# Loading the two halves of an operand from two DMA queues, in a compressed interaction network on eight cores

## The chip, the cores and the metric

The kernel runs on all 8 cores of one Trainium2 chip. The batch of 2048 rows is split, 256 rows to a core, and every core runs the same program on its own rows; nothing is exchanged. The metric is the device time in microseconds of the slowest core.

## The reference

39 embedding tables are looked up for each row of the batch, which gives `e` of shape (2048, 39, 16). Three layers of a compressed interaction network follow, then a small perceptron:

```
x0 = xk = e                                   # (batch, 39 fields, 16)
for layer, (W, b) in enumerate(params):       # W: (39, fields of xk, 128)
    z = relu(einsum('bhd,bkd,hks->bsd', x0, xk, W) + b)
    if not the last layer:
        xk = z[:, :64];  direct.append(z[:, 64:])
    else:
        direct.append(z)
h = concat([sum over d of direct, dense_ctx])  # (batch, 272)
h = relu(h @ W_top1 + b_top1)
h = relu(h @ W_top2 + b_top2)
y = h @ W_top3
```

## The kernel before, in words

**Tiles.** A core's 256 rows are worked in 16 chunks of 16 rows, so that a chunk has 16 x 16 = 256 columns (`W`, 1 KB in fp32). A layer is a sum over products of a field of x0 with a field of xk. VectorE forms the products with fields on the partitions, and TensorE multiplies them by the weights and sums them in PSUM. Layers 1 and 2 need, for each field of x0, that field's row repeated over 64 partitions. `xh` holds these copies: 128 partitions, the lower 64 with one field and the upper 64 with another, five tiles to a part (`GT`), four parts to a chunk (`PARTS`), 20 tiles in all. It has 12 slots (`SLOTS`), which is three chunks (`AHEAD`). Layer 0 uses `pair0` and `x0_three` instead, shifted copies of all 39 fields on 117 partitions, in two buffers.

**A group** is one part of one layer of one chunk. Its work goes through four engines: VectorE multiplies (`multiply`, L676) into one of five `prod` buffers; ScalarE rounds the last two or three of the five tiles to fp32r (`high`, L576, in the last part also L575 for an upper half); GpSimd subtracts that from the product (`low`, L473); TensorE sums the whole tiles (L730), the highs (L737) and, two groups later, the lows (L749, L753). Layer 0 has two groups to a chunk and no highs or lows (L719). When a layer of a chunk is summed, ScalarE applies bias and relu (L522): this gives `xk1` after layer 0 and `xk2` after layer 1, on which the next layer's products wait.

**The order of the groups** is written out in `sequence`: layer 0 of chunk 0; layer 1 of chunk 0; layer 0 of chunk 1; layer 1 of chunk 1; two parts of layer 2 of chunk 0; layer 0 of chunk 2; the other two parts; layer 1 of chunk 2; two parts of layer 2 of chunk 1; layer 0 of chunk 3; the other two; and from there layer 1 of chunk c, layer 0 of chunk c + 1, layer 2 of chunk c - 1. Every engine goes through this list in its own program, with semaphores between them.

**Lookups and transfers.** GpSimd looks up five times 128 rows for a chunk with indirect DMAs (L445). Fifteen come ahead of everything, for chunks 0 to 2; the others follow `low` instructions, one after each of the first 16 and then after five of eight. Chunk 0 is spread over the partitions by TensorE and needs no transfers. For a later chunk SP's program runs in this order:

- `store_x0` (L378, three DMAs) waits for the lookups and stores them to a DRAM scratch tensor, `x0_rows`.
- `load_pair0` (L394 and L397, three DMAs each) waits until they are stored and until the two-deep buffers are free, and loads `x0_three` and `pair0`.
- `load_xh` (L405) loads a part of `xh`. The pieces come from `halves`: the lower half in one DMA and the upper half in one, in the last part in two, 9 DMAs to a chunk. Each reads the same rows of the scratch tensor once for each of 64 partitions.

For chunk 1 the order is store, pair, the first two parts of `xh`, the store of chunk 2, the other two parts. For chunk 2 it is pair, two parts, the store of chunk 3, two parts; its slots held the staged weights before, so that SP waits until these are split (`s_wlow`). From chunk 3 on it is pair, the store of the next chunk, and the four parts, each behind a wait for the products that read its slot last (layer 2 of chunk c - 3, the same part). All this is one queue, SP's. ScalarE issues only two small loads at the start (L481, L482).

**ScalarE's program** (from L563) runs through the groups. At a group of layers 1 and 2 it waits for the products and writes the highs. Behind them, at fixed places in the list, come `copy_x0` (L531), `activate0`, `activate1` and `activate2` (L522), and `split_weights` (L507), which rounds the staged weights. `activate0(1)`, which writes `xk` for layer 1 of chunk 1, stands at the last group of layer 0 of chunk 1 (`last_of(0, 1)`).

Of the kernel before, what the change touches and what calls it, by code (L numbers as in the profile page):

```python
# [26 lines left out]
HALF = S // 2  # L27
# [3 lines left out]
CHUNKS = 16  # L31
# [3 lines left out]
W = RW * D  # L35
# [16 lines left out]
PARTS = TK // GT  # L52
# [11 lines left out]
AHEAD = 3  # L64
# [52 lines left out]
def first_of(layer, c):  # L117
    return INDEX[Group(layer, c, 0)]


def last_of(layer, c):
    return INDEX[Group(layer, c, (len(PARTS0) if layer == 0 else PARTS) - 1)]
# [7 lines left out]
def is_stacked(part):  # L130
    return part == PARTS - 1
# [21 lines left out]
def build(nc, dense_t_in, ids, table, w0_fwd, w0_swp, w12, small, wt1, wt2, out):  # L153
# [5 lines left out]
    with ctx:  # L159
        def sb(name, shape, dt=F32):  # L160
            return ctx.enter_context(nc.sbuf_tensor(name, shape, dt))
# [4 lines left out]
        def sem(name):  # L166
            return ctx.enter_context(nc.semaphore(name))

        x0_rows = nc.dram_tensor("x0_rows", (CHUNKS * XROWS * W,), F32, kind="Internal")
# [10 lines left out]
        xh = sb("xh", [P, SLOTS, GT, W])  # L180
# [30 lines left out]
        PIECES = 2  # L211
# [46 lines left out]
        s_wlow = sem("w_low_ready")  # L258
        s_hzero = sem("lower_halves_zeroed")
        s_gather = [sem(f"looked_up{c}") for c in range(CHUNKS)]  # L260
        s_x0 = [sem(f"x0_stored{i}") for i in range(2)]
        s_three = [sem(f"x0_three_loaded{i}") for i in range(2)]
        s_pair0 = [sem(f"pair0_loaded{i}") for i in range(2)]
        s_xh = [sem(f"xh_loaded{slot}") for slot in range(SLOTS)]
# [22 lines left out]
        def x0_at(c, field):  # L287
            return (c * XROWS + field) * W

        def xh_slot(c, part):  # L290
            return (c * PARTS + part) % SLOTS

        def halves(part):

            many = GT - is_stacked(part)
            pieces = [(0, 0, 2 * part * GT, GT), (HALF, 0, (2 * part + 1) * GT, many)]
            return pieces + [(HALF, many, 2 * part * GT + many, 1)] * (many < GT)
# [5 lines left out]
        def loads_of(c):  # L303

            return (c + 1) // 2
# [8 lines left out]
        def prod_sub(s):  # L314
            return prod[:, SUBS[s] % PRODS, GT - SPLIT[GROUPS[SUBS[s]].part]:GT, :]

        def high_sub(s):
            part = GROUPS[SUBS[s]].part
            first = MAX_SPLIT + 1 - SPLIT[part] if is_stacked(part) else 0
            return high[:, s % HIGHS, first:first + SPLIT[part], :]  # L320
# [4 lines left out]
        def piece(i):  # L325
            return slice(i * SPLITS, (i + 1) * SPLITS)

        @block.sync
        def _(sp):
# [71 lines left out]
            def load_xh(c, part):  # L401

                slot = xh_slot(c, part)
                for lo, t, field, many in halves(part):
                    sp.dma_start(xh[lo:lo + HALF, slot, t:t + many, :],  # L405
                                 bass.AP(x0_rows, x0_at(c, field), [[0, HALF], [1, many * W]])
                                 ).then_inc(s_xh[slot], 16)

            store_x0(1)
            for c in range(1, AHEAD):  # L410
                load_pair0(c)

                sp.wait_ge(s_x0col, 1)
                if c == AHEAD - 1:

                    sp.wait_ge(s_wlow, PIECES)
                for part in range(PARTS):
                    if part == PARTS // 2:
                        store_x0(c + 1)
                    load_xh(c, part)  # L420
            for c in range(3, CHUNKS):
                load_pair0(c)
                if c + 1 < CHUNKS:
                    store_x0(c + 1)
                for part in range(PARTS):

                    sp.wait_ge(s_prod, INDEX[Group(2, c - AHEAD, part)] + 1)
                    load_xh(c, part)
# [50 lines left out]
        def _(act):  # L479
# [19 lines left out]
            def fill(i):  # L499
                act.wait_ge(s_fillps, i + 1)  # L500
                act.activation(xh[:, 0:PARTS].rearrange("p s t w -> p (s t w)")[:, 2 * i * W:2 * (i + 1) * W],
                               fill_ps[FILL_BANK[i]], ACT.Copy).then_inc(s_fill, 1)

            def split_weights(i):
                act.wait_ge(s_stage[i][0], 16)
                act.wait_ge(s_stage[i][1], 3 * 16)
                act.activation(w_high[:, piece(i), :], stage[i], ACT.Copy).then_inc(s_whigh, 1)  # L507
# [13 lines left out]
            def relu(dst, layer, c, lo, hi):  # L521
                return act.activation(dst, z_of(layer, c)[lo:hi], ACT.Relu, bias=bias_sb[lo:hi, layer:layer + 1])  # L522

            def copy_x0(c):

                act.wait_ge(s_three[c % 2], 16 * JT * loads_of(c))

                act.wait_ge(s_prod, last_of(0, c - 1) + 1)
                if c == 1:
                    act.wait_ge(s_fill, FILLS)  # L530
                act.activation(x0_ps[0:ROWS0, 0:W], x0_three[0:ROWS0, c % 2, :], ACT.Copy).then_inc(s_x0ps, 1)  # L531

            def activate0(c):
                act.wait_ge(s_main, last_of(0, c) + 1)
                if c == 0:

                    act.wait_ge(s_fill, FIRST_FILLS)
                else:
                    act.wait_ge(s_prod, last_of(1, c - 1) + 1)
                relu(xk1[0:HALF, 0:W], 0, c, 0, HALF)  # L540
                relu(xk1[HALF:S, 0:W], 0, c, 0, HALF).then_inc(s_xk1, 1)
                if c >= 2:

                    act.wait_ge(s_red01, c - 1)
                relu(direct01[0:HALF, c % 2, :], 0, c, HALF, S).then_inc(s_z[0], 1)

            def activate1(c):
                act.wait_ge(s_lowsum, subs_until(last_of(1, c)))
                if c >= 2:

                    act.wait_ge(s_prod, last_of(2, c - 2) + 1)
                relu(xk2[c % 2][0:HALF, 0:W], 1, c, 0, HALF)
                relu(xk2[c % 2][HALF:S, 0:W], 1, c, 0, HALF).then_inc(s_xk2, 1)
                relu(direct01[HALF:S, c % 2, :], 1, c, HALF, S).then_inc(s_z[1], 1)

            def activate2(c):
                act.wait_ge(s_lowsum, subs_until(last_of(2, c)))
                if c >= 2:

                    act.wait_ge(s_red2, c - 1)  # L560
                relu(direct2[:, c % 2, :], 2, c, 0, S).then_inc(s_z[2], 1)

            for n, g in enumerate(GROUPS):  # L563
                if g.layer:
                    s = SUB_OF[n]
                    if n == first_of(1, 1):
                        activate1(0)
                    act.wait_ge(s_prod, n + 1)
                    if s >= HIGHS:

                        act.wait_ge(s_main, SUBS[s - HIGHS] + 1)
                        act.wait_ge(s_low, s - HIGHS + 1)
                    both = SPLIT[g.part] - is_stacked(g.part)
                    if is_stacked(g.part):
                        act.activation(high_sub(s)[HALF:P, both, :], prod_sub(s)[HALF:P, both, :], ACT.Copy)  # L575
                    act.activation(high_sub(s)[:, 0:both, :], prod_sub(s)[:, 0:both, :], ACT.Copy).then_inc(s_high, 1)  # L576
                for c in range(CHUNKS):
                    if c and n == first_of(0, c) - (3 if c > 1 else 1):
                        copy_x0(c)
                    if n == min(last_of(0, c) + LAG, first_of(1, c) - 1):  # L580
                        activate0(c)
                        if c == 0:

                            for i in range(FIRST_FILLS, FILLS):
                                fill(i)
                    if c == 0 and n == last_of(1, 0):
                        split_weights(1)
                    if c and n == min(last_of(1, c) + LAG + 2, first_of(2, c) - 1):
                        activate1(c)
                    if n == min(last_of(2, c) + LAG + 2, len(GROUPS) - 1):  # L590
                        activate2(c)
# [305 lines left out]
```

## Time and profile before

| | us |
|---|---|
| median of 3 runs | 350.12 |
| lowest and highest of them | 348.69, 393.45 |
| profiled execution, slowest core (core 4), first to last instruction | 348.3 |
| profiled execution, fastest core (core 1) | 342.0 |

| engine | busy us | share of the span |
|---|---|---|
| TensorE, matmuls | 330.7 | 95% |
| GpSimd | 275.7 | 79% |
| VectorE | 235.2 | 68% |
| ScalarE | 173.0 | 50% |

The profile is of one execution, and the page shows its slowest core; times within it are counted from that core's first instruction. The one time given for the profiled execution is this span; a run's time also holds what lies around it. In a row of the order of time stand start and duration in us, engine, line and operation, result and operands, the number of instructions merged into the row, and in brackets how long the engine had been idle and what ended that. DMA engines are 16 to a core, and their share is the mean busy share.

### The profile page before, as it was taken

The numbers are of one execution on the slowest core, as the hardware profiler recorded it, in microseconds if no ns is written. First come the engines' busy times: TensorE is split into PE (matmuls) and PEld (weight loads), VectorE is DVE, ScalarE is ACT, GpSimd is POOL, SyncE is SP. The second block draws the span as 40 slices with busy tenths as digits, with TensorE's granted clock in tenths as the row PEclk, the third lists the DMA queues.
The fourth block names the chain that finished last, engine by engine and source line by source line (L and its number), as shares of the span: only waits on it lengthen the run. The fifth ranks groups of instructions, "written<-read, shape, count | busy, mean of one in ns | idle before, by whom it ended". The sixth has DMA issues, their size and how long they took to land.

```text
span 348.3 us, 5698 instructions; the slowest of 8 cores (342.0 to 348.3 us)
## 1 busy us (share of the span) xinstructions
PE 330.7 (95%) x1962; PEld 300.6 (86%) x1962; DVE 235.2 (68%) x210; ACT 173.0 (50%) x317; POOL 275.7 (79%) x216
## 2 busy tenths in 40 slices
PE   8588579997999999999999999999999999999997
PEld 8478459995999999999999999999999999999895
DVE  1663258584798886868686868687787877867610
ACT  5474043553646372827272736455463728274423
POOL 5437819999999999898989899999998766749630
PEclk9999769999999999999999999999999999999999
DMA  5565999799999999999999998989799999510000
GB/s 109 133 178 92 191 218 193 144 206 234 210 228 213 229 217 224 203 219 204 218 199 223 206 224 163 225 182 221 156 228 193 220 201 229 143 52 0 2 0 0
DMA packets 37194, 60.34 MB, mean 173 GB/s; under 512 B 21421, under 2 KB 26201, under 8 KB 37166
## 3 DMA queue, kind: packets, MB, share of 16 engines
q1 hardware_dynamic: 34430, 59.31, 77.4%
q0 software_dynamic: 2560, 0.66, 2.4%
q8 instruction: 15, 0.25, 0.4%
q14 instruction: 13, 0.11, 0.1%
q10 hardware_dynamic: 176, 0.02, 0.0%
HBM read 59.00 MB, written 0.97 MB: 172 GB/s over the span
## 4 chain that ended last, share of the span: by engine, by line
PE 74%; POOL 12%; issue 7%; DMA 6%; ACT 0%; POOLq 0%
PE z_xk L730 18%; PE z L730 16%; PE z L719 10%; PE z_xk L737 9%; PE z L737 8%; POOL low L473 6%; POOL emb L445 6%; PE z_xk L749 5%; DMA emb<-in_table_dram,rows_sb 5%; PE z L749 4%; PE z_xk L832 1%; DMA ids_sb<-in_ids_dram 1%; PE z_xk L753 1%; PE z L753 0%; PE z L837 0%
## 5 line engine op out<-in xcount | busy, mean ns | idle before, releaser
L473 POOL TENSOR_TENSOR low<-prod,high 128x768 fp32r<-128x768 f32 (+1 forms) x128 | 197.3, 1561 | 31.9 <-ACT high L576 29.3
L576 ACT ACTIVATE high<-prod 128x768 fp32r<-128x768 f32 (+2 forms) x128 | 85.8, 683 | 68.2 <-DVE prod L676 66.9
L676 DVE TENSOR_TENSOR prod<-xh,xk 128x1280 f32<-128x1280 f32 x64 | 92.3, 1482 | 32.3 <-ACT xk L522 18.5
L676 DVE TENSOR_TENSOR prod<-xh,z_xk 128x1280 f32<-128x1280 f32 x64 | 92.9, 1484 | 26.1 <-POOL low L473 16.4
L445 POOL DMA_INDIRECT emb<-in_table_dram,rows_sb x80 | 77.1, 964 | 23.8 <-DMA emb<-in_table_dram,rows_sb 10.9
L730 PE MATMUL z<-prod,w_whole 128*128 128x256 f32 x320 | 80.6, 382 | 2.5 <-ACT direct L522 2.5
L730 PE MATMUL z_xk<-prod,w_whole 128*128 128x256 f32 x320 | 79.5, 378 | 0.0
L730 PEld LDWEIGHTS z<-prod,w_whole 128*128 128x128 f32 x320 | 56.5, 191 | 8.0 <-ACT direct L522 2.7
L730 PEld LDWEIGHTS z_xk<-prod,w_whole 128*128 128x128 f32 x320 | 55.8, 189 | 5.5 <-issue 0.3
L719 PE MATMUL z<-prod,w_sb 117*128 117x256 f32 (+1 forms) x224 | 56.5, 393 | 4.1 <-DVE prod L676 4.1
L719 PEld LDWEIGHTS z<-prod,w_sb 117*128 117x128 f32 (+1 forms) x224 | 41.9, 198 | 9.4 <-issue 4.5
L737 PE MATMUL z<-high,w_high 128*128 128x256 f32 x144 | 49.5, 368 | 0.0
L676 DVE TENSOR_TENSOR prod<-pair,x_ps 117x1024 f32<-117x1024 f32 (+1 forms) x30 | 32.1, 1084 | 24.8 <-POOL low L473 13.8
L737 PE MATMUL z_xk<-high,w_high 128*128 128x256 f32 x144 | 48.8, 364 | 0.0
L737 PE MATMUL z<-high,w_low 128*128 128x256 f32 x144 | 37.2, 283 | 0.0
L749 PE MATMUL z<-low,w_high 128*128 128x256 f32 x160 | 35.1, 318 | 2.1 <-POOL low L473 2.1
L737 PE MATMUL z_xk<-high,w_low 128*128 128x256 f32 x144 | 36.7, 280 | 0.0
L749 PE MATMUL z_xk<-low,w_high 128*128 128x256 f32 x160 | 28.9, 283 | 1.1 <-POOL low L473 1.1
L749 PEld LDWEIGHTS z<-low,w_high 128*128 128x128 f32 x160 | 25.7, 192 | 4.4 <-POOL low L473 2.9
L522 ACT ACTIVATE z_xk<-z,small_sb 64x256 f32<-64x256 f32 x32 | 14.0, 437 | 31.0 <-PE z L753 30.1
L737 PEld LDWEIGHTS z<-high,w_low 128*128 128x128 f32 x144 | 27.7, 192 | 1.7
L737 PEld LDWEIGHTS z<-high,w_high 128*128 128x128 f32 x144 | 27.7, 192 | 1.7
(84 smaller groups left out, 248.3 us busy)
## 6 DMA issues: line engine op xcount, KB each, us to landing
xh<-x_rows SPq DMA_DIRECT2D x105, 320.0 KB
pair<-x_rows SPq DMA_DIRECT2D x45, 273.0 KB
xh<-x_rows SPq DMA_DIRECT2D x15, 256.0 KB
x_three<-x_rows SPq DMA_DIRECT2D x45, 39.0 KB
emb<-in_table_dram,rows_sb POOLq DMA_INDIRECT x80, 4.0
w_whole<-in_w_dram SPq DMA_DIRECT2D x4, 320.0 KB, 3.1
xh<-in_W_top_dram SPq DMA_DIRECT2D x2, 512.0 KB, 3.9
xh<-x_rows SPq DMA_DIRECT2D x15, 64.0 KB
```

What stands on the lines that cost most here:

```text
L445: pool.indirect_dma_start(emb[:, at, :], None, table, bass.IndirectOffsetOnAxis(ap=rows_sb[:, at:at + 1], axis=0)).then_inc(s_gather[at // ...
L473: pool.tensor_tensor(low_sub(s), prod_sub(s), high_sub(s).bitcast(F32), ALU.subtract).then_inc(s_low, 1)
L522: return act.activation(dst, z_of(layer, c)[lo:hi], ACT.Relu, bias=bias_sb[lo:hi, layer:layer + 1])
L576: act.activation(high_sub(s)[:, 0:both, :], prod_sub(s)[:, 0:both, :], ACT.Copy).then_inc(s_high, 1)
L676: dve.tensor_tensor(prod_tiles(n), one, other.unsqueeze(1).broadcast_to([rows, many, W]), ALU.mult).then_inc(s_prod, 1)
L719: mm = pe.matmul(acc, w0_sb[0:rows, t, :], prod_tiles(n)[0:rows, at, :], start=first, stop=t == T0 - 1)
L730: pe.matmul(acc, w_whole[:, whole_at(g.layer, g.part) + at, :], prod_tiles(n)[:, at, :], start=first, stop=False)
L737: mm = pe.matmul(acc, w[:, split_at(g.layer, g.part) + at, :], high_sub(s)[:, at, :], start=False, stop=False)
L749: mm = pe.matmul(z_of(g.layer, g.chunk), w_high[:, split_at(g.layer, g.part) + at, :], low_sub(s)[:, at, :], start=False, stop=False)
L753: mm = pe.matmul(z_of(g.layer, g.chunk), w_low[:, split_at(g.layer, g.part) + at, :], low_sub(s)[:, at, :], start=False, stop=True)
L832: mm = pe.matmul(h2_ps[m], wt2_sb[:, k, m * P:(m + 1) * P], h1[:, k, :], start=k == 0, stop=k == M1 - 1)
```

## The change

The lower halves of `xh` stay in SP's queue. The upper halves of every chunk but chunk 3 are issued by ScalarE, in a new function `load_upper_xh(c, part)`, which waits until chunk c's lookups are stored. It is called at three places of ScalarE's program:

- chunk 1: all four parts at the last group of layer 1 of chunk 0, behind `split_weights(1)` and ahead of `copy_x0(1)`;
- chunk 2: all four parts at the last group of layer 0 of chunk 1, behind a wait for the split weights and ahead of `activate0(1)`;
- chunk 4 and later: one part behind the highs of each group of layer 2 of chunk c - 3. The products of that group, for which the highs have waited, are the last to read the slot.

Chunk 3 is loaded by SP alone, both halves.

```diff
                 for lo, t, field, many in halves(part):
-                    sp.dma_start(xh[lo:lo + HALF, slot, t:t + many, :],
-                                 bass.AP(x0_rows, x0_at(c, field), [[0, HALF], [1, many * W]])
-                                 ).then_inc(s_xh[slot], 16)
+                    if lo == 0 or c == AHEAD:
+                        sp.dma_start(xh[lo:lo + HALF, slot, t:t + many, :],
+                                     bass.AP(x0_rows, x0_at(c, field), [[0, HALF], [1, many * W]])
+                                     ).then_inc(s_xh[slot], 16)
...
+            def load_upper_xh(c, part):
+
+                act.wait_ge(s_x0[c % 2], 16 * 3 * loads_of(c))
+                slot = xh_slot(c, part)
+                for lo, t, field, many in halves(part):
+                    if lo:
+                        act.dma_start(xh[lo:lo + HALF, slot, t:t + many, :],
+                                      bass.AP(x0_rows, x0_at(c, field), [[0, HALF], [1, many * W]])
+                                      ).then_inc(s_xh[slot], 16)
+
             for n, g in enumerate(GROUPS):
+                if n == last_of(0, 1):
+                    act.wait_ge(s_wlow, PIECES)
+                    for part in range(PARTS):
+                        load_upper_xh(2, part)
                 if g.layer:
...
                     act.activation(high_sub(s)[:, 0:both, :], prod_sub(s)[:, 0:both, :], ACT.Copy).then_inc(s_high, 1)
+                    if g.layer == 2 and AHEAD < g.chunk + AHEAD < CHUNKS:
+
+                        load_upper_xh(g.chunk + AHEAD, g.part)
...
                     if c == 0 and n == last_of(1, 0):
                         split_weights(1)
+                        for part in range(PARTS):
+                            load_upper_xh(1, part)
```

## Rows read from the trace of the kernel before

**Rows 1.** The page's 40 slices of 8.7 us, in tenths: GpSimd and DMA.

```profile
POOL 5437819999999999898989899999998766749630
...
DMA  5565999799999999999999998989799999510000
```

**Rows 2.** Busy us by engine (instructions), clock, DMA share, GB/s: two chunks.

```profile
61.55:80.02 18.47, 17.60 (x108) 16.08 (x108) 12.77 (x12) 9.78 (x18) 17.25 (x14) 1.00 0.85 185
...
116.96:135.43 18.47, 18.47 (x114) 17.04 (x113) 14.42 (x13) 9.75 (x18) 17.41 (x14) 1.00 1.01 225
```

**Rows 3.** Spans and mean clock of two cores.

```profile
core 1: 342.0 us, clock 0.990
...
core 4: 348.3 us, clock 0.985
```

**Rows 4.** Order of time, core 4, GpSimd: the first low of chunk 1.

```profile
50.52 1.83 POOL L473 TENSOR_TENSOR low<-prod,high 128x768 fp32r<-128x768 f32 x1 [7.73 <-ACT high L576]
```

**Rows 5.** The same row on core 1.

```profile
44.09 1.82 POOL L473 TENSOR_TENSOR low<-prod,high 128x768 fp32r<-128x768 f32 x1 [3.27 <-ACT high L576]
```

**Rows 6.** Order of time, core 4, ScalarE, 25 to 50 us.

```profile
28.46 1.26 ACT L507 ACTIVATE w_high<-xh 128x1280 fp32r<-128x1280 f32 x1
32.79 0.39 ACT L531 ACTIVATE x_ps<-x_three 117x256 f32<-117x256 f32 x1 [3.07 <-DMA x_three<-x_rows]
46.79 0.89 ACT L522 ACTIVATE xk<-z,small_sb 64x256 f32<-64x256 f32 x2 [13.61 <-PE z L719]
```

**Rows 7.** Order of time, core 4, SP's DMA issues, 30 to 47 us.

```profile
30.02 1.20 SPq L397 DMA_DIRECT2D pair<-x_rows  x3
...
40.25 1.41 SPq L378 DMA_DIRECT2D x_rows<-emb  x3
41.70 3.05 SPq L405 DMA_DIRECT2D xh<-x_rows  x5
45.84 1.13 SPq L394 DMA_DIRECT2D x_three<-x_rows  x3
```

**Rows 8.** Order of time, core 4, VectorE, 36 to 50 us.

```profile
38.80 2.08 DVE L676 TENSOR_TENSOR prod<-pair,x_ps 117x1024 f32<-117x1024 f32 x2 [7.56 <-DMA pair<-x_rows]
47.77 5.68 DVE L676 TENSOR_TENSOR prod<-xh,xk 128x1280 f32<-128x1280 f32 x4 [6.88 <-issue]
```

**Rows 9.** Busy time by stretch, columns as in rows 2: three stretches.

```profile
12.00:13.00 1.00, 1.00 (x6) 0.58 (x4) 0.00 (x0) 0.00 (x0) 0.70 (x2) 1.00 0.99 354
...
39.00:41.00 2.00, 0.83 (x2) 0.77 (x3) 1.89 (x2) 0.00 (x0) 1.83 (x3) 0.60 0.99 224
...
77.00:88.00 11.00, 8.99 (x48) 7.20 (x47) 5.68 (x6) 4.39 (x9) 10.29 (x9) 1.00 1.02 231
```

**Rows 10.** Order of time, core 4, SP's DMA issues, 74 to 84 us.

```profile
74.62 6.20 SPq L405 DMA_DIRECT2D xh<-x_rows  x9
...
82.35 1.20 SPq L397 DMA_DIRECT2D pair<-x_rows  x3
```

**Rows 11.** Order of time, core 4, VectorE: layer 0 of chunk 4.

```profile
95.53 2.08 DVE L676 TENSOR_TENSOR prod<-pair,x_ps 117x1024 f32<-117x1024 f32 x2 [1.31 <-DMA pair<-x_rows]
```

**Rows 12.** Order of time, core 4, TensorE: layer 0 of chunk 4.

```profile
98.33 1.89 PE L719 MATMUL z<-prod,w_sb 117*128 117x256 f32 x8
```

**Rows 13.** Order of time, core 4, ScalarE: two highs, the later of layer 1.

```profile
198.72 1.15 ACT L576 ACTIVATE high<-prod 128x256 fp32r<-128x256 f32 x2
```

**Rows 14.** Order of time, core 4, TensorE: first matmul on that later high.

```profile
202.10 0.47 PE L737 MATMUL z<-high,w_high 128*128 128x256 f32 x1
```

**Rows 15.** SP's issues of xh, core 4: duration ns, min/median/max.

```profile
L405 SPq DMA_DIRECT2D xh<-x_rows x135: 444/597/3890, 31.3 to 287.9; - x135
```

**Rows 16.** ScalarE's second issue at the start, core 4, columns as in rows 15.

```profile
L482 ACTq DMA_DIRECT2D dense_t<-in_dense_t_dram x1: 448/448/448, 3.3 to 3.3; - x1
```

## The prediction

> **What bounds the kernel now.** I read the spans of all cores first, then the 40 slices, then the stretches of one chunk, then the order of time around the places that the diff touches.
>
> The span falls into three stages. From about 100 us on TensorE sets the pace. A chunk takes 18.47 us, and in the stretch from 116.96 us TensorE is busy in all of it; in the stretch from 61.55 us it is not (17.60) [rows 2]. Between 50 and 97 us GpSimd sets it: its digits stand at 9 [rows 1], and in the stretch from 61.55 us it is busy for 17.25 of 18.47 us [rows 2], the rest being the small gaps between 14 instructions. It works off one residual (`low`) and one table lookup after another without waiting for data. This run begins with the first `low` of chunk 1, at 50.52 us on core 4, after 7.73 us of idling for ScalarE's `high` [rows 4]. Core 1 begins it at 44.09 us [rows 5]. The spans are 348.3 and 342.0 us [rows 3]: 348.3 - 50.52 = 297.8 and 342.0 - 44.09 = 297.9. So whatever happens before that `low`, the rest takes 297.8 us. The end moves one for one with this start, as long as nothing new stalls later.
>
> What leads to 50.52? VectorE waits 7.56 us for the transfer of pair(1), the chunk-1 operand of layer 0, and multiplies from 38.80 us [rows 8]. TensorE sums it, and ScalarE, idle for 13.61 us, writes `xk` at 46.79 us [rows 6]. VectorE multiplies chunk 1 from 47.77 us [rows 8]. Meanwhile the DMA engines are full from 35 us to 290 us, but for a dip at 60 us [rows 1].
>
> **The change part by part.** I write up(c) and lo(c) for the upper and lower halves of chunk c's `xh`. Each is 1.28 MB (four tiles of five rows of 1 KB on 64 partitions), in 5 and 4 DMAs. The bytes are the same in sum; 70 of 135 issues leave SP (14 chunks times 5) and go to ScalarE.
>
> *Price of an issue.* SP's 135 have a median of 597 ns, from 444 to 3890 [rows 15]. ScalarE has issued a DMA before at 448 ns [rows 16]. I take SP's group of five, 3.05 us [rows 7], for ScalarE's five.
>
> *up(1).* ScalarE issues it after its second weight split, which ends at 28.46 + 1.26 = 29.72 us [rows 6], so until 32.8 us. Its next instruction waited for x_three until 32.79 us anyway [rows 6], so the issuing is free. But these 1.28 MB now enter the engines beside pair(1), which SP issues from 30.02 us [rows 7], and no longer behind it. If the engines take from both queues in turn, up to pair(1)'s own 0.82 MB goes first: at the 224 GB/s of 39 to 41 us [rows 9] that is 3.7 us, the upper bound; the lower is 0. I take 1.5 us, as the engines are only filling up at 30 us: `xk` could then be written at 46.79 + 1.5 = 48.3 us.
>
> *up(2).* This is the step that costs. It stands ahead of the activation that writes `xk` at 46.79 us, and waits until chunk 2's lookups are stored. SP stores them from 40.25 us and, once they have landed, goes on at 45.84 us [rows 7]. So ScalarE cannot start its five issues before about 45.84 us and is through at 45.84 + 3.05 = 48.89 us, while `xk` was written from 46.79 us: 2.1 us late. Queued behind it are both halves of `xk`, the `xk2` activations and chunk 1's first `high`, for which GpSimd's long run waits. What does the landing itself do? Later, by the half of up(1) that was not ahead of the store before, 0.64 MB at 224 GB/s or 2.9 us: 5.0 us late, the upper bound. Or earlier, if two halves in flight are faster than one. The row for that is the stretch from 12 to 13 us, where weights go to all 128 partitions: 354 GB/s at a share of 0.99, against 224 GB/s for halves at the same share [rows 9]. Then the store lands right after its issue ends, near 43 us, and the five issues are through at 46.8 us: 0, the lower bound. I take the unchanged landing, 2.1 us, between the two. The 1.5 us of pair(1) lies inside it; this is a maximum, not a sum.
>
> By the Trainium skill's SBUF — State Buffer, section Door 1: The DMA port swizzle, 64 partitions on one side reach only half of the DMA ports; the 354 against 224 GB/s agree in direction, and by that rule this term would lie near 0. By the Trainium skill's DMA: Bandwidth & Descriptors, section Issuing engines are not separate DMA queues, issuing from several engines saves only issue time; by that rule it lies near 5.0. No run here has shown both queues loading halves at once.
>
> *up(2) before 62 us, up(4) before pair(4).* SP today holds back the second half of chunk 2's loads behind its wait for the lookups of chunk 3; their 0.64 MB of upper halves now go early, into the dip at 60 us. Nothing is gained directly: GpSimd's run covers it. But from here SP's queue is the one to watch. SP issues the whole of xh(3) from 74.62 us and pair(4) behind it from 82.35 us [rows 10]; pair(4) lands at 95.53 us [rows 11] with DMA at a share of 1.02 and 231 GB/s [rows 9]. TensorE needs it at 98.33 us [rows 12]; with 1.2 us for the multiplication the slack is 1.6 us. ScalarE now issues up(4) behind the highs of layer 2, chunk 1, from 77 to 89 us, past pair(4). That puts 1.28 MB ahead, less the 0.64 MB that went early: 0.64 MB at 231 GB/s is 2.8 us, less the slack of 1.6: 1.2 us. Bounds: 1.28 / 0.231 - 1.6 = 3.9 us, and 0 when two halves in flight go at 354 GB/s. I take 1.2.
>
> *Chunks 5 to 15.* Five issues a chunk on ScalarE, hidden while TensorE is the bound. The tightest place is the row of activations before layer 1's first part. The `high` that ends at 198.72 + 1.15 = 199.87 us [rows 13] gets three issues ahead of it, two of them behind the last part: 3 x 0.597 = 1.8 us, so 201.7 us; TensorE takes it at 202.10 us [rows 14]. The cover is 0.4 us. If it is gone, each chunk pays the excess. Bounds: 0, and at SP's longest, 3890 ns, 3.3 us for one such issue in a chunk. I take 0, by the median. SP gets shorter by 3 us a chunk, which is worth nothing, as it waits for lookups and for slots.
>
> **Sum.** 2.1 + 1.2 = 3.3 us: span 348.3 + 3.3 = 351.6 us. The median of the runs, 350.12, lies 1.8 us above the profiled span; so I predict 353.4 us.
>
> **The rivals.**
>
> *Both halves at once are faster.* For it: 354 against 224 GB/s [rows 9]. Then the store of chunk 2 lands near 43 us, pair(4) stays in its slack, and both terms go to 0 to 0.5 us: 350.1 to 350.6 us. Against it: in no row do both halves travel at once, so nothing says that the two queues fall on different halves. It cannot go far below before, as nothing shortens GpSimd's run or TensorE's 18.47 us.
>
> *The queues only share.* For it: a share of 0.99 to 1.02 in the stretches with halves [rows 9], so no engine is free. Both upper bounds hold: 350.1 + 5.0 + 3.9 = 359.0 us, slower by 2.5%. Place: `xk` of chunk 1 and pair(4). It decides from about 7 us in sum, that is if the rate with both queues stays at or under 231 GB/s. The Trainium skill's rule on issuing engines, above, would make it this.
>
> *ScalarE's issues stall TensorE in every chunk.* Place: the `high` of layer 1's first part, once per chunk, 12 times for chunks 4 to 15, of which the first falls into GpSimd's stage. It decides from about 0.75 us per issue, where 3 issues use up 1.8 + 0.4 us. At 1.0 us: 3.0 - 2.2 = 0.8 us a chunk, times 11 is 9 us, on top of the 3.3: about 362 us. For it: SP's longest issues, up to 3890 ns, fall in the backlog [rows 15]. Against it: the median, and ScalarE's own 448 ns [rows 16], and a queue that never holds more than a few of its DMAs.
>
> **How the numbers follow.** Moderate delay as summed: 0.56, own range 351.5 to 356. Both halves faster: 0.20. Queues only share: 0.13. ScalarE stalls: 0.09. Something earlier than I can see, over 2% faster: 0.02. A measurement of this kernel can tell about 2%, 7 us, from no change. Faster by more than that takes a start of the GpSimd run 7 us earlier on the slowest core; nothing in the diff moves the transfers of pair(1) forward, hence 0.02. Slower by more: the last two rivals, 0.22 less a little for the first of them falling short. I set 0.20; within 2% 0.78. The range, 349.8 to 360, takes in the first rival whole, and of the slower ones the sharing queues.
>
> **What would show it.** Right: ScalarE's issues of up(2) begin when SP goes on with x_three of chunk 2 and end some 2 us after TensorE's last sum of layer 0, chunk 1; GpSimd's run starts near 52.6 us on core 4; the multiplication for layer 0, chunk 4 waits longer than 1.31 us for pair(4); stretches of 18.47 us with TensorE busy throughout afterwards. Wrong: an unchanged start of the run (faster halves: then the DMA rate between 32 and 44 us is well over 224 GB/s), or TensorE stretches longer than 18.47 us, with waits for `high`.

## The result and the profile after

The median after the change is 378.23 us in 5 runs, against 350.12 before. Executions in which one die was disturbed are in this median, but not in the ratio of the times, which is 1.0463 with a 95% interval of 1.0406 to 1.0519. So the change costs 4.6%, some 16 us; the forecast of 353.4 and the whole range up to 360 are too low. The profiled execution took 362.93 us; its span is 12.8 us longer than the one before (361.1 against 348.3).

The spans of the cores after [rows 3 before]:

```profile
core 1: 360.4 us, clock 0.967
...
core 4: 361.1 us, clock 0.972
```

The page's chain of work that ended last, by engine and by line:

```profile
PE 59%; DMA 27%; SPq 5%; issue 3%; DVE 2%; POOL 2%; ACT 1%; ACTq 1%; DVEq 0%
DMA x_rows<-emb 16%; PE z_xk L750 14%; PE z L750 12%; PE z L739 9%; PE z_xk L757 7%; PE z L757 6%; DMA emb<-in_table_dram,rows_sb 6%; DMA pair<-x_rows 5%; PE z_xk L769 4%; PE z L769 3%; DVE prod L696 2%; SPq L406 2%; POOL emb L446 2%; SPq L397 1%; SPq L394 1%
```

DMA makes up 27% of the chain; on the page of the kernel before it is 6%. Of the 27%, 16 are the landing of the small stores of lookups (`x_rows`) and 5 that of `pair`: transfers that SP issues, not the `xh` that moved (the other 6 are the table lookups). That is the first sign that the loss is not on ScalarE alone.

Where does it arise? The kernel before had one fixed point: from the first `low` of chunk 1 the rest took 297.8 us [rows 3 to 5]. The same `low` after, GpSimd in order of time on core 4:

```profile
51.64 1.83 POOL L474 TENSOR_TENSOR low<-prod,high 128x768 fp32r<-128x768 f32 x1 [11.72 <-ACT high L591]
```

And on core 1:

```profile
55.91 1.83 POOL L474 TENSOR_TENSOR low<-prod,high 128x768 fp32r<-128x768 f32 x1 [14.43 <-ACT high L591]
```

On core 1 the rest takes 360.4 - 55.91 = 304.5 us, on core 4 361.1 - 51.64 = 309.5. So there are two losses: the start of the run (up to 56.28 us, on core 5, against 50.52 on the latest core before: 5.8 us), and 6.6 and 11.7 us behind it on these two cores, where the prediction had 1.2 and at most 3.9.

**The start.** Core 1, SP's DMA issues in order of time:

```profile
33.04 2.08 SPq L378 DMA_DIRECT2D x_rows<-emb  x3
...
49.01 1.23 SPq L394 DMA_DIRECT2D x_three<-x_rows  x3
```

ScalarE on the same core:

```profile
49.07 3.00 ACTq L570 DMA_DIRECT2D xh<-x_rows  x5
52.18 0.89 ACT L523 ACTIVATE xk<-z,small_sb 64x256 f32<-64x256 f32 x2 [17.03 <-issue]
```

TensorE on the same core, the last products of layer 0 of chunk 1:

```profile
42.55 1.46 PE L739 MATMUL z<-prod,w_sb 117*128 117x256 f32 x6
```

The sum is there at 42.55 + 1.46 = 44.01 us, and `xk` is written at 52.18: `xk` is held up for 8.2 us, first for the store of chunk 2, then for its five issues (3.00 us, as priced). The store needs 49.01 - 33.04 = 16.0 us from its issue until SP passes its wait; on this core before it was 33.74 to 41.65, 7.9 us. On core 5 something else is late, VectorE's operand:

```profile
44.73 2.09 DVE L696 TENSOR_TENSOR prod<-pair,x_ps 117x1024 f32<-117x1024 f32 x2 [12.01 <-DMA pair<-x_rows]
```

The same row of core 2 begins at 35.69 us, no later than before (36.70). What differs between the two cores is the lead that SP has: on core 2 it issues `x_three` at 26.81 and ScalarE up(1) at 28.98 us, on core 5 27.34 and 27.52. This holds throughout. Five kernels of this study issue up(1) at this place, on 8 cores each. Where SP's `x_three` leads by less than 0.9 us, pair(1) is 12 to 16 us on its way from its issue to the product; where it leads by 2 us or more, 7 to 10 us; in the kernel before it was 7.3 to 8.8 us.

**Chunk 4.** Core 4, VectorE [rows 11 before]:

```profile
97.41 1.49 DVE L696 TENSOR_TENSOR prod<-xh,xk 128x1280 f32<-128x1280 f32 x1 [3.12 <-DMA xh<-x_rows]
104.01 2.09 DVE L696 TENSOR_TENSOR prod<-pair,x_ps 117x1024 f32<-117x1024 f32 x2 [5.12 <-DMA pair<-x_rows]
```

Core 4, SP's issues:

```profile
84.77 1.61 SPq L397 DMA_DIRECT2D pair<-x_rows  x3
89.10 1.75 SPq L378 DMA_DIRECT2D x_rows<-emb  x3
...
104.99 1.13 SPq L394 DMA_DIRECT2D x_three<-x_rows  x3
```

Core 4, the table of DMA queues from 91 to 95 us: packets, MB, share of the 16 engines' time. q1 is SP's queue, q10 ScalarE's, q0 the table lookups:

```profile
q1 hardware_dynamic: 162, 0.47, 50.1%
q10 hardware_dynamic: 128, 0.47, 49.9%
```

pair(4) is 19.2 us on its way (84.77 to 104.01) instead of 13.2 [rows 10, 11], because SP's queue gets only half of the engines while up(4) goes. The median of the eight cores is 19.4 us instead of 14.2. And it is not only pair(4): the store of chunk 5's lookups stands behind it, and pair(5) can't be issued until that has landed, at 104.99 us (15.9 us after its issue; before, 87.49 to 96.45, 9.0 us). So the delay is handed on from chunk to chunk: over the whole span SP waits 76.4 us, in 13 waits, for these stores to land ahead of the next `x_three`, where it was 11.7 us in 5. The table of waits on core 4, us in total, times, longest:

```profile
DVE prod L696 <- DMA pair<-x_rows: 28.1, 6, 8.4
```

Before it was 11.0 us in 4, most of it the 7.56 us of chunk 1 [rows 8]. Is the rate at least higher? Core 4, stretches with both queues at work and the steady chunk, columns as in rows 2:

```profile
39.00:44.00 5.00, 2.94 (x7) 2.41 (x8) 2.09 (x2) 0.00 (x0) 0.92 (x1) 0.50 1.02 231
80.00:88.00 8.00, 6.66 (x33) 5.22 (x33) 3.93 (x3) 2.68 (x6) 7.47 (x7) 1.00 0.98 216
116.96:135.43 18.47, 18.47 (x114) 17.04 (x113) 14.15 (x13) 9.75 (x18) 17.14 (x13) 1.00 1.02 196
```

No: 196 to 231 GB/s, where one queue had 224 to 231 [rows 2, 9]. The last row shows also what did go as argued: where nothing is late, TensorE is busy in all of the 18.47 us, ScalarE's issues notwithstanding.

**What TensorE loses.** Core 4 from the first `low` of chunk 1 to the end, after and before, columns as in rows 2:

```profile
51.64:361.10 309.46, 298.86 (x1757) 271.66 (x1755) 213.97 (x183) 150.12 (x278) 249.59 (x185) 0.98 0.81 167
50.52:348.31 297.79, 293.80 (x1758) 268.12 (x1757) 214.53 (x183) 150.28 (x278) 249.54 (x185) 1.00 0.82 177
```

Of the 11.7 us TensorE stands for 6.6 more (10.6 instead of 4.0), and for 5.1 it is busy longer with the same work. The two long waits that are new on this core:

```profile
100.51 0.58 PE L757 MATMUL z<-high,w_high 128*128 128x256 f32 x1 [3.72 <-ACT high L591]
164.83 3.58 PE L739 MATMUL z<-prod,w_sb 117*128 117x256 f32 x8 [2.94 <-DVE prod L696]
```

The first stands behind the late `xh` of 97.41 us, the second behind pair(7), for which VectorE waited 7.86 us. The eight matmuls of the second row took 1.89 us where nothing waited [rows 12]. The granted clock is 1.00 (2.4 GHz) when TensorE comes to a stand at 96.79 and 161.89 us, 0.50 (1.2 GHz) from 100.00 to 106.67 and from 164.70 to 168.10 us, and then 1.00 again. So a late operand cost more here than the wait: each of the two waits was followed by a stretch at the lower clock. The prediction had no term for that.

### The profile page after: what moved, and what is told of

It reads as the page before. It is cut to its first block, busy times and chain, and to the rows that moved or that the text cites. A ratio compares the mean times of both kernels' runs of the same rounds, so it can differ in the third digit from the quotient of the medians.

```text
span 361.1 us, 5699 instructions; the slowest of 8 cores (354.2 to 361.1 us)
## 1 busy us (share of the span) xinstructions
PE 335.5 (93%) x1962; PEld 304.2 (84%) x1962; DVE 235.6 (65%) x210; ACT 172.8 (48%) x317; POOL 277.1 (77%) x216
## 4 chain that ended last, share of the span: by engine, by line
PE 59%; DMA 27%; SPq 5%; issue 3%; DVE 2%; POOL 2%; ACT 1%; ACTq 1%; DVEq 0%
DMA x_rows<-emb 16%; PE z_xk L750 14%; PE z L750 12%; PE z L739 9%; PE z_xk L757 7%; PE z L757 6%; DMA emb<-in_table_dram,rows_sb 6%; DMA pair<-x_rows 5%; PE z_xk L769 4%; PE z L769 3%; DVE prod L696 2%; SPq L406 2%; POOL emb L446 2%; SPq L397 1%; SPq L394 1%
## 5 line engine op out<-in xcount | busy, mean ns | idle before, releaser
L446 POOL DMA_INDIRECT emb<-in_table_dram,rows_sb x80 | 78.3, 979 | 19.6 <-issue 9.1
L750 PE MATMUL z<-prod,w_whole 128*128 128x256 f32 x320 | 82.1, 388 | 3.7 <-ACT direct L523 3.7
L739 PE MATMUL z<-prod,w_sb 117*128 117x256 f32 (+1 forms) x224 | 57.6, 399 | 10.4 <-DVE prod L696 10.4
L750 PEld LDWEIGHTS z<-prod,w_whole 128*128 128x128 f32 x320 | 57.4, 194 | 9.5 <-ACT direct L523 3.9
```

What stands on the lines that cost most here:

```text
L446: pool.indirect_dma_start(emb[:, at, :], None, table, bass.IndirectOffsetOnAxis(ap=rows_sb[:, at:at + 1], axis=0)).then_inc(s_gather[at // ...
L739: mm = pe.matmul(acc, w0_sb[0:rows, t, :], prod_tiles(n)[0:rows, at, :], start=first, stop=t == T0 - 1)
L750: pe.matmul(acc, w_whole[:, whole_at(g.layer, g.part) + at, :], prod_tiles(n)[:, at, :], start=first, stop=False)
```

## The experiments

Theory S: what costs is the order of the transfers (up(c) ahead of what SP has to deliver) and ScalarE's wait ahead of `xk`; neither the issuing nor the second queue costs anything by itself. The rivals have a letter where they are tested. Ratios are to the kernel before.

**Half of the change alone.** Chunks 1 and 2 on ScalarE, SP loads all from chunk 3 on:

```
-                    if lo == 0 or c == AHEAD:
+                    if lo == 0 or c >= AHEAD:
...
-                    if g.layer == 2 and AHEAD < g.chunk + AHEAD < CHUNKS:
+                    if False:
```

> The changed kernel with ScalarE's queue for chunks 1 and 2 only; from chunk 3 on SP loads both halves. Theory S (shared DMA engines; a queue that holds a bulk load delays the urgent transfers of the other, and a wait in ScalarE's program holds up all behind it): the start of GpSimd's run is as late as in the changed kernel, 51 to 56 us, and from there the end follows in some 298 us, as before: 352 to 356 us. Rival M (the loss after 100 us is the price of the late start, given on): the whole loss stays, 362 us or more.

Measured: 357.24 us, 1.0203 (1.0143 to 1.0263), 1.2 us above the expected; the run of lows starts at 51.3 to 56.6 us, and the rest is 298 to 299 us, as before. M falls: the later loss is not the price of the late start. The other half, ScalarE from chunk 4 on (up(1) and up(2) taken out, `c <= AHEAD` in the test above):

> ScalarE issues the upper halves from chunk 4 on only; chunks 1 to 3 are SP's alone, as before. Theory S: nothing moves before 75 us, GpSimd's run starts as in the kernel before, and the whole loss is that pair(4) and the last part of xh(3) are overtaken by the upper halves of chunk 4: 4 to 6 us over before, 354 to 356 us, with waits of VectorE for pair(4) of over 4 us. Rival R: 60 of 70 issues are left, so some 10 us over before, 360 us, with TensorE waiting for highs in each chunk.

Measured: 357.35 us, 1.0213 (1.0136 to 1.029), 1.4 us above what S said. The start is as before, 44.1 to 47.6 us, the rest 302 to 308. On core 4 chunk 4 is late as in the whole change:

```profile
91.11 1.49 DVE L690 TENSOR_TENSOR prod<-xh,xk 128x1280 f32<-128x1280 f32 x1 [3.66 <-DMA xh<-x_rows]
97.02 2.09 DVE L690 TENSOR_TENSOR prod<-pair,x_ps 117x1024 f32<-117x1024 f32 x2 [4.42 <-DMA pair<-x_rows]
```

2.0% and 2.1% make 4.2%, within the interval of the whole: the runs fit two losses of one size that add up.

**The issues without the bytes.** SP loads all; ScalarE keeps its waits and issues as many DMAs of 4 bytes per partition, into a tile that nobody reads:

```
+                        act.dma_start(tiny[:, at:at + 1],
+                                      bass.AP(x0_rows, x0_at(c, field), [[0, HALF], [1, 1]])
+                                      ).then_inc(s_tiny, 16)
```

> SP loads everything as in the kernel before; ScalarE waits at the same places and issues as many DMAs over as many partitions, but of 4 bytes a row into a tile that nobody reads. Theory S: the bytes are what costs, so after chunk 1 nothing is lost; what stays is that xk of chunk 1 is written after the store of chunk 2 has landed (45.8 us on core 4) and five issues of 3.0 us: 1 to 4 us over before, 351 to 354 us. Rival R: the issues are all there, so the whole loss is there, 360 us or more.

Measured: 354.59 us, 1.0133 (1.0071 to 1.0194), 0.6 us above S and far from R's 360. Core 2, SP's issues:

```profile
36.90 1.40 SPq L380 DMA_DIRECT2D x_rows<-emb  x3
...
45.88 1.23 SPq L396 DMA_DIRECT2D x_three<-x_rows  x3
```

ScalarE on that core:

```profile
45.94 3.04 ACTq L573 DMA_DIRECT2D tiny<-x_rows  x5
49.08 0.89 ACT L526 ACTIVATE xk<-z,small_sb 64x256 f32<-64x256 f32 x2 [13.56 <-issue]
```

TensorE's sum of layer 0 ends at 44.16 us here, so `xk` is held up for 4.9 us, with the store landing in 9.0 us. The run of lows starts at 48.7 to 52.8 us. 60 issues in later chunks cost nothing on six cores, where the rest is 298 to 299 us. On the two slowest, cores 4 and 7, it is 301.9 and 301.6: VectorE waits 4.46 and 4.71 us for pair(4) there, and why is not shown. So the loss of every chunk that R expected is not there, and the wait ahead of `xk` is worth at most the 1.3%, as some of it arises on these two cores behind the start.

**up(1) alone.** The halves do not say which of up(1) and up(2) makes the start late:

```
-                    if lo == 0 or c == AHEAD:
+                    if lo == 0 or c != 1:
```

(up(2) and the later loads on ScalarE are taken out.)

> Of the change only up(1): ScalarE loads the upper halves of chunk 1, SP all else. Theory S: while pair(1) travels, up(1) takes half of the engines; the run of lows of chunk 1 starts 2 to 5 us later on most cores, the rest stays 298 us: 351 to 355 us. Rival B (the loss at the start is only ScalarE's wait ahead of xk): the start as before, 348.5 to 350.5 us.

Measured: 358.48 us, 1.0207 (1.0144 to 1.0269), 3.5 us more than S said at most; the run of lows starts at 50.9 to 58.1 us on all eight cores, and the rest is 298 to 300. B falls: up(1) by itself costs all that up(1) and up(2) cost together. Core 2, VectorE:

```profile
46.64 2.09 DVE L692 TENSOR_TENSOR prod<-pair,x_ps 117x1024 f32<-117x1024 f32 x2 [15.18 <-DMA pair<-x_rows]
```

ScalarE, the one that reads `x_three`:

```profile
29.75 4.27 ACTq L570 DMA_DIRECT2D xh<-x_rows  x5
37.83 0.39 ACT L532 ACTIVATE x_ps<-x_three 117x256 f32<-117x256 f32 x1 [7.90 <-DMA x_three<-x_rows]
```

The table of DMA queues on that core from 31 to 38 us:

```profile
q10 hardware_dynamic: 233, 0.99, 80.1%
q1 hardware_dynamic: 168, 0.21, 13.5%
```

Here lies the size that the prediction lacked. The two queues get packets through in numbers of one order, 168 and 233. But SP's are those of `x_three` (39 rows of 1 KB in each of 3 DMAs, 0.12 MB in all) and only then of `pair` (rows of 7 KB), ScalarE's of up to 5 KB. In 7 us SP moves 0.21 MB and ScalarE 0.99, though both began to issue at 29.75 us. pair(1) comes 9.9 us later than on this core before (36.70), and 6.6 of them have passed when `x_three` is read (37.83 against 31.20). By the Trainium skill, DMA: Bandwidth & Descriptors, section Queues, rings and completion order, each DMA engine goes round the queues that have work, a packet at a time; these rows agree in kind, though the counts are not equal.

**up(2) moved.** First behind `xk`, but ahead of the highs of chunk 1 (the four lines of up(2) go below `activate0` of chunk 1):

> The changed kernel, but ScalarE issues the upper halves of chunk 2 behind the activation that writes xk of chunk 1 instead of ahead of it. Theory S (the two queues only share the DMA engines: whatever ScalarE's queue carries delays what SP's queue holds, and ScalarE's wait for the store of chunk 2 holds up xk): on core 1 xk was written at 52.2 us while TensorE's sum had ended at 44.0, so up to 8 us come back there, about 1 us on core 4, none on core 5, whose pair(1) came late. The slowest core gains 1 to 5 us: 358 to 364 us. Pair(4) is still late. Rival R (the issues themselves cost, by their time in ScalarE's program ahead of the highs): no issue is removed, only moved, so a gain of at most 3 us.

Measured: 369.87 us, 1.058 (1.0476 to 1.0684): a miss. The wait was only moved. On cores 0 to 4 VectorE's products of chunk 1 begin at 41.5 to 45.2 us, but the lows at 50.0 to 53.7, as ScalarE now stands ahead of the highs; on cores 5 to 7 pair(1) was late. R allowed a gain of at most 3 us, so this run does not tell it from S. Then behind these highs:

```
-                if n == last_of(0, 1):
...
+                if n == last_of(1, 1):
```

> The changed kernel, with the upper halves of chunk 2 issued behind the highs of layer 1 of chunk 1, so that ScalarE waits for no store ahead of them. In e1 the wait stood ahead of these highs still. Theory S: GpSimd's run starts when pair(1) allows it, some 2 to 5 us earlier than in the changed kernel on most cores; pair(4) and pair(5) are overtaken as before, so the run from there takes 303 to 309 us: 355 to 360 us. Rival B (the bytes of up(1) beside the store and pair(1) are the whole of the late start, not the wait): no gain, 362 us or more.

Measured: 361.88 us, 1.0381 (1.0295 to 1.0467). ScalarE's stand is gone, and core 1 begins its lows at 44.94 us. Four cores begin them at 52.2 to 55.1 us nonetheless: the product from pair(1) is at 41.9 to 44.2 us there. S's time is missed by 2 us, and the interval reaches up to the whole change's ratio, so that by the time B cannot be ruled out: taking the wait away gains little while up(1) stands where it does.

**Both behind what is urgent.** With that known: up(1) behind the activation that reads `x_three` of chunk 1, up(2) as just now, SP alone from chunk 3:

```
                         copy_x0(c)
+                        if c == 1:
+                            for part in range(PARTS):
+                                load_upper_xh(1, part)
```

> ScalarE loads the upper halves of chunks 1 and 2 alone, as in the run at 357.24 us, but behind what is urgent: up(1) behind the activation that reads x_three of chunk 1 (so x_three has landed and pair(1) is issued), up(2) behind the highs of layer 1, chunk 1. SP loads all of xh from chunk 3 on. Theory S (what costs is the order of the transfers and of ScalarE's instructions, not the second queue): chunk 1's product from pair at 35 to 39 us and the run of lows at 44 to 50.5 us on every core, as before, and 349 to 352 us. Rival Q (a second queue costs at the start wherever it is issued): pair(1) still late on several cores, 354 us or more. A gain, under 348 us, is expected by neither.

Measured: 350.72 us, 1.0032 (1.0001 to 1.0063). S holds at the start, Q falls. On all cores pair(1)'s product is at 34.7 to 37.4 us and the lows start at 43.5 to 47.7; the latest is core 1:

```profile
47.70 1.82 POOL L474 TENSOR_TENSOR low<-prod,high 128x768 fp32r<-128x768 f32 x1 [4.99 <-ACT high L587]
```

The same bytes on the same queue, behind what is urgent: of the 2.0% that they cost, 0.3 are left. It is no gain over the kernel before. Nor is it quite free: the rest is 298 to 302 us on seven cores, but 304.3 on the slowest, core 5, where VectorE waits 4.18 us for pair(4).

**How much overtakes.** From chunk 4 on, but one DMA of 0.32 MB a chunk instead of five with 1.28 MB (`or part` added to the test, `g.part == 0` to ScalarE's):

> As the run with ScalarE loading from chunk 4 on (357.35 us), but ScalarE takes only the upper half of part 0 of each chunk, one DMA of 0.32 MB instead of five with 1.28 MB. Theory S (what overtakes costs its own bytes): pair(4) is late by about 0.32 / 0.23 = 1.4 us instead of 5.6, and the time is 350 to 353 us. Rival F (any second queue with work costs the same, whatever its bytes): 355 us or more.

Measured: 352.82 us, 1.0076 (1.0044 to 1.0109), as S said. pair(4) is 15.6 us on its way (median of the eight cores), 14.2 before and 19.8 with all of up(4): 1.4 and 5.6 us more, in the ratio of the bytes. The loss in time shrinks less, from 2.1% to 0.8%. Leaving out up(4) instead, so that ScalarE loads all upper halves, but from chunk 5 on:

> ScalarE issues the upper halves from chunk 5 on only. Theory S: pair(4) comes as before; pair(5) and pair(6) have more slack (3.7 and 5.3 us in the kernel before) and are overtaken by one chunk each, so 0 to 4 us over before: 350 to 354 us. Rival R: 55 of 70 issues are left, some 9 us over before, 359 us.

Measured: 362.03 us, 1.0392 (1.0308 to 1.0477): a miss. R's 359 is nearer, but R's cause, the issues, was all there in the kernel with tiny DMAs and did not cost that. The next pair is overtaken just as well. Core 4, SP's issue and VectorE's product:

```profile
90.93 1.20 SPq L397 DMA_DIRECT2D pair<-x_rows  x3
```

```profile
112.47 2.09 DVE L690 TENSOR_TENSOR prod<-pair,x_ps 117x1024 f32<-117x1024 f32 x2 [8.24 <-DMA pair<-x_rows]
```

21.5 us on its way; before it was issued at 97.63 and multiplied from 112.18, in 14.6 us. The table of DMA queues from 98 to 111 us shows why:

```profile
q1 hardware_dynamic: 1230, 1.34, 52.6%
q10 hardware_dynamic: 380, 1.25, 46.8%
```

1.25 MB of up(5), issued behind pair(5), go beside it. Why its median is above that of the kernel with up(4) as well stays open; the profiled executions of the two have nearly the same longest span, 355.7 and 355.5 us.

**Is it the repeated reading?** In the kernel before, all 64 partitions of a half read the same row. Here they read 64 different rows of the weights instead, so `xh` holds weights and not the lookups, and the output is not the reference's:

```
-                                 bass.AP(x0_rows, x0_at(c, field), [[0, HALF], [1, many * W]])
+                                 w12[lo:lo + HALF, 2 * t:2 * (t + many), :].rearrange("p (t a) s -> p t (a s)", a=2)
```

> The kernel before, but xh is filled with 64 different rows of the weights, each read once, instead of one row of the scratch tensor read 64 times (the output is then not the reference's: layers 1 and 2 multiply by other numbers). Same bytes, same queue, same halves. It measures what holds loads of halves at 205 to 235 GB/s where loads to all 128 partitions ran at 354. Theory H (the half of the partitions is the limit): the rate stays, 200 to 240 GB/s in full stretches, same time. Theory D (the repeated reading of the same rows is the limit): over 300 GB/s, a DMA share well under 0.9 in the steady stretches, and VectorE waits for pair nowhere after 60 us; the time falls by at most 1 us, as GpSimd and TensorE are the bound there.

Measured: 348.61 us, 0.9975 (0.9945 to 1.0005). Core 4, columns as in rows 2:

```profile
39.00:44.00 5.00, 2.75 (x16) 2.31 (x14) 1.59 (x2) 2.47 (x6) 2.04 (x2) 1.00 1.08 230
...
116.96:135.43 18.47, 18.47 (x113) 17.05 (x112) 14.74 (x14) 9.75 (x19) 17.43 (x15) 1.00 1.00 213
```

The rate stays, as H said and D did not, so reading one row 64 times is not what holds it at 224 GB/s.

**The other way round: pair on ScalarE's queue.** SP loads all of `xh`; ScalarE issues `x_three` and `pair` of chunks 4 to 15, behind the third high of layer 2 of the chunk three before:

```
+                    if g.layer == 2 and g.part == 2 and AHEAD < g.chunk + AHEAD < CHUNKS:
+                        load_pair0_act(g.chunk + AHEAD)
```

> The kernel before with the roles turned round: SP loads all of xh, and from chunk 4 on ScalarE issues x_three and pair, six DMAs a chunk, behind the highs of part 2 of layer 2 of chunk c - 3. Theory S: now it is the urgent transfer that overtakes the bulk, so VectorE waits for pair nowhere after 90 us, and the time is that of the kernel before, 348 to 351 us. Rival R (issues in ScalarE's program cost by themselves, or two queues are slower whatever they carry): 355 us or more.

Measured: 410.94 us, 1.1739 (1.1654 to 1.1824), the largest miss of the study. Core 5, ScalarE:

```profile
126.77 0.78 ACTq L570 DMA_DIRECT2D x_three<-x_rows  x2
...
149.09 0.87 ACTq L570 DMA_DIRECT2D x_three<-x_rows  x2
```

VectorE:

```profile
142.32 2.08 DVE L692 TENSOR_TENSOR prod<-pair,x_ps 117x1024 f32<-117x1024 f32 x2 [8.16 <-DMA pair<-x_rows]
```

From the issue to the product 15.6 us, from the product to the next issue 6.8: a loop of 22.3 us, where a chunk may take 18.47. The place was a chunk too late: SP issues pair(c) before it waits for the products of layer 2 of chunk c - 3. The same with the issue behind the last high of layer 1 of the chunk two before, some 10 us earlier (in the kernel before, on core 4, these highs end at 95.1 and 105.9 us):

```
+                    if g.layer == 1 and g.part == PARTS - 1 and AHEAD < g.chunk + 2 < CHUNKS:
+                        load_pair0_act(g.chunk + 2)
```

> Kernel before, but x_three and pair of chunks 4 to 15 are issued by ScalarE behind the last high of layer 1 of the chunk two ahead of them; SP loads all of xh. Theory S (two queues with work each get half of every DMA engine): pair(5), issued near 95 us, alternates with xh(4) and lands within 9 to 12 us of its issue, so before the multiplication near 112 us; VectorE hardly waits for pair from chunk 4 on, and the time is 347 to 352 us. Rival F (pair on ScalarE's queue is late by itself, and that made the run with the issue in layer 2 slow): VectorE waits 5 us or more for pair in most chunks, over 360 us.

Measured: 355.81 us, 1.0175 (1.014 to 1.0211). F falls, as from chunk 4 on VectorE never waits for `pair` on the slowest core (core 6). S's time is missed by 4 us all the same, for once ScalarE waits for the store of chunk 4:

```profile
78.83 1.76 ACTq L570 DMA_DIRECT2D x_three<-x_rows  x3
80.62 1.47 ACTq L573 DMA_DIRECT2D pair<-x_rows  x3
82.14 0.47 ACT L523 ACTIVATE direct<-z_xk,small_sb 128x256 f32<-128x256 f32 x1 [8.39 <-issue]
```

These 8.39 us fall into a stage without slack. A start at chunk 5, which would avoid them, was not tried.

## Why the prediction was wrong

The bounds of the stages held, and so did the frame: the end moves with the first `low` of chunk 1, and some 298 us follow where nothing new is late (up(1) and up(2) alone). Four terms failed, all on one point: what a second queue does to SP's.

- *pair(1), 1.5 us, at most 3.7.* Measured alone: 9.9 us on core 2, 5.2 to 10.1 on the eight cores, and 7.5 on the latest core's start (58.06 against 50.52). The step that failed is "up to pair(1)'s own 0.82 MB goes first". It counts bytes of pair(1) alone. The queues shared the engines by packets, and ahead of pair(1) in SP's queue stood `x_three` with packets of 1 KB. In the whole change it strikes some cores alone, those on which SP's `x_three` has a lead of under 2 us. The forecast's time of issue, after 29.72 us, was late as well: up(1) went out from 26.98 us on core 4 (see the last section).
- *up(2) ahead of `xk`, 2.1 us, bounds 0 and 5.0.* The mechanism is as described: ScalarE's five issues begin when SP passes its wait for the store, and take 3.00 us. The step that failed is the unchanged landing: on core 1 the store took 16.0 us instead of 7.9, 8.1 more, where the upper bound allowed 2.9. With the issues alone the stand costs at most 1.3%; in the whole change the latest start is 5.8 us later, past the upper bound. That the two are a maximum and no sum fits the runs: 2.0% together, 2.1% for up(1) alone, at most 1.3% for the wait alone.
- *up(4) before pair(4), 1.2 us, at most 3.9.* Measured: 3.12 us for the last part of `xh` of chunk 3, which is SP's too, and 5.12 us for pair(4). pair(4) was 19.2 us on its way instead of 13.2, 6.0 more, and all of up(4) at the rate of that stretch is 1.28 / 0.216 = 5.9 us. So the step that failed is "less the 0.64 MB that went early": little was given back, as pair(4) is 19.4 us on its way here and 19.8 where no up(2) went early (medians of the eight cores). And the sum prices the wait alone, not the stretches at the lower granted clock behind it: on core 4 TensorE's matmuls took 5.1 us longer from the first `low` on.
- *Chunks 5 to 15, nothing.* ScalarE's cover was judged rightly: its issues do not stall TensorE in every chunk (six cores of the kernel with tiny DMAs; the stretch of 18.47 us). But the step asked only about ScalarE. up(5) overtakes pair(5) as up(4) does pair(4), and the small store behind it, for which the next pair waits, takes 15.9 us instead of 9.0. "SP gets shorter by 3 us a chunk, which is worth nothing" missed that SP's queue also gets slower.

Of the rivals, "the queues only share" had the mechanism, and its condition (both queues together at or under 231 GB/s) is what the rows show; with its bounds of 5.0 and 3.9 it gave 359.0 us, still too little for the reasons above. "Both halves at once are faster" is refuted: 231, 216 and 196 GB/s. The prediction took the port rule to put its term near 0; for two transfers at once these rows say otherwise. By the Trainium skill, DMA: Bandwidth & Descriptors, section Rules for kernel authors, transfers to two disjoint halves of the partitions share the same engines, from one queue or two; the trace agrees. "ScalarE stalls TensorE in every chunk" is refuted too.

Open: why 64 partitions get 224 GB/s and both halves together no more, where the weights had 354 [rows 9]; how the later loss divides among the chunks on the cores other than core 4; and why pair(4) is late on two cores with tiny DMAs.

## What to carry to other kernels

Before a transfer is moved to a second queue, list what stays on the first one and is due soon: with the engines already full, the second queue took about half of the turns here, and what waited in the first was late by the bytes that passed it (more where its own packets were small). Look at every transfer of the chain, small stores included, and at all chunks, not only the first. A bulk load moved behind the urgent ones cost 0.3% here, and a DMA on a computing engine is cheap to issue (five in 3.0 us), but its wait stops everything queued behind it.

## What the hardware showed beyond that

- Two queues with work got equal shares of the DMA engines with packets of like size (50.1% and 49.9%), but 13.5% and 80.1% with mostly 1 KB against 4 to 5 KB.
- ScalarE's DMAs without an open wait are issued while its activations run. Core 4 after, in order of time:

```profile
27.80 1.26 ACT L508 ACTIVATE w_high<-xh 128x1280 fp32r<-128x1280 f32 x1
28.19 1.90 ACTq L570 DMA_DIRECT2D xh<-x_rows  x3
30.21 0.39 ACT L532 ACTIVATE x_ps<-x_three 117x256 f32<-117x256 f32 x1 [1.15 <-issue]
```

The three issues begin 0.9 us before the activation that stands ahead of them in the program ends. The first two of the five, at 26.98 and 27.52 us, begin before it has started. So up(1) entered the engines earlier than the 29.72 us of the prediction, on core 5 together with SP's `x_three`.
